# One gather of zero rows between GpSimd's last residual piece and its wait for the patch table

## The chip, the cores and the metric

The kernel runs on one Trainium2 chip, as the same program on 8 cores. Each core has TensorE (PE), VectorE (DVE), ScalarE (ACT), GpSimd (POOL) and SyncE (SP), an on-chip memory of 128 partitions (SBUF), accumulators (PSUM), and 16 DMA engines that move data between SBUF and device memory. The metric is the device time in microseconds (us) of the slowest core. The profile shows one execution on that core.

## What is computed

Two layers on x of shape (4, 128, 48, 48) in float32. The first is a non-local block: 1x1 convolutions, attention over 2304 pixels and 576 pooled keys, another 1x1 convolution with batch normalisation over the whole batch, and a residual. The second is a modulated deformable 3x3 convolution: a 3x3 convolution gives offsets and masks for each pixel and tap, the image is sampled bilinearly at the shifted places, and the samples are multiplied by the weights.

```python
f = jnp.einsum('bcn,bcm->bnm', theta_x, phi_x)
a = jax.nn.softmax(f, axis=-1)
y = jnp.einsum('bnm,bcm->bcn', a, g_x).reshape(B, Ci, H, Wd)
W_y = batchnorm_train(conv1x1(y, Ww, bw), gamma, beta)
x = W_y + x                                              # first layer
...
om = _conv3x3(x, w_off, b_off)                           # offsets and masks
py = hg + ky[None, :, None, None] + off_y
px = wg + kx[None, :, None, None] + off_x
cols = _bilinear_gather(x, py, px) * mask[:, None]       # four corners per tap
out = jnp.einsum('bckhw,ock->bohw', cols, w.reshape(O, C, KK))
...
return jax.nn.relu(out)
```

## The kernel before

Each pair of cores has one image, and each core computes half of its rows (24 of 48, 1152 pixels in 9 chunks of 128). Since batch normalisation needs statistics of the whole batch, every core computes the attention of all four images: 72 tiles of 128 queries. This is TensorE's long stage. ScalarE, VectorE and GpSimd work beside it; GpSimd scales the exponentials of each tile (`a_sb`, L1292).

Then comes the turn to the second layer. The normalised rows with the residual added stand in `xp` in five pieces of ScalarE and VectorE (L879, L1144) and a sixth, the last, that GpSimd does alone (L1326 and L1328). TensorE transposes `xp` in 19 tiles of 128 pixels, in six groups (`TABLE_ENDS`), each group twice: the second time one row lower. ScalarE and VectorE copy the transposes from PSUM to `stage` (L886, L1151), and SyncE stores each group to the patch table in device memory as soon as both copies are there (L408). An entry of the table holds the 128 channels of a pixel and of the pixel below it, so that 2 KB from one entry on hold the four corners of a bilinear sample. Ahead of the entries lie 49 rows of zeros, which SyncE stored from `zeros` near the program's start (`gaps_stored`).

Meanwhile TensorE computes the offsets (L665), and VectorE turns them into indices (`idx`) and weights (`wts`), chunk 0 first. GpSimd then waits for the zero rows, for the six stores (`tab_stored`) and for the indices, and issues 81 gathers (L1341), 9 taps for each of 9 chunks: an indirect DMA in which each of the 128 partitions fetches its 2 KB from the table into `patch`, at the place that `idx` names. VectorE and ScalarE multiply the corners by the weights and add them, TensorE transposes the samples and multiplies them by the weights of the convolution.

The order of the instructions on each engine is written out by hand, and semaphores hold the engines together. `patch` lies in the memory that the attention's tiles held before. The code around the change, GpSimd's last residual piece and what follows it:

```python
pool.tensor_tensor(rows, rows, x_own[...], ALU.add).then_inc(last_ready, 1)
patches = table[:, :].rearrange("r (e i) -> (r e) i", i=1)
pool.wait_ge(gaps_stored, 16)
for g in range(NGRP):
    pool.wait_ge(tab_stored[g], 16)
```

Of the kernel before, what the change touches and what calls it, by code (L numbers as in the profile page):

```python
# [32 lines left out]
U32 = mybir.dt.uint32  # L33
# [11 lines left out]
CH = 128  # L45
# [16 lines left out]
PW = W + 1  # L62
# [44 lines left out]
def deformable_nonlocal(nc, x, w_0, w_off, w_conv, base_in, out):  # L107
    ctx = ExitStack()
    with ctx:
        def sb(name, shape, dt=F32, scope=ctx):  # L110
            return scope.enter_context(nc.sbuf_tensor(name, shape, dt))

        def sem(name):
            return ctx.enter_context(nc.semaphore(name))

        table = nc.dram_tensor("patch_table", [TROWS, 2 * C], F32)
# [11 lines left out]
        stats = sb("stats", [C, UNITS - 1, 6])  # L128
        merged = sb("merged", [C, 3 + 6])
        mv = sb("mv", [C, 2])  # L130
        var2 = sb("var2", [C, 2])
        sd2 = sb("sd2", [C, 2])
        mean_b = sb("mean_b", [C, 1])
# [32 lines left out]
        patch = sb("patch", [CH, NCH, KK, 4, C])  # L166
# [41 lines left out]
        x_loaded = [sem(f"x_loaded{h}") for h in range(len(X_PIECES))]  # L208
        pad_zeroed = sem("pad_zeroed")
        gaps_stored = sem("gaps_stored")  # L210
        pg_done = sem("pg_done")
        pooled = sem("pooled")
        bias_first = sem("bias_first")
# [53 lines left out]
        def x_of(u):  # L267

            src, at = (x_own, u * UN) if u < UPI else (x_rest, (u - UPI) * UN)
            return src[:, at:at + UN]  # L270
# [36 lines left out]
        def x_unit_at(n):  # L307

            b, t = divmod(n, TPI)
            u = t - UPI - 2  # L310
            return UPI * (b + 2) + u if b + 2 < B and 0 <= u < UPI else None

        def rows_of(r0, r1):

            return xp[:, r0 * PW:r1 * PW].rearrange("p (r w) -> p r w", w=PW)[:, :, 1:1 + W]
# [13 lines left out]
        def set_of(n):  # L329

            return next(i for i, (c0, c1) in enumerate(SETS) if c0 <= n < c1)
# [5 lines left out]
        def last_group(n):  # L337

            return max(j for j, g in enumerate(TAP_GROUPS) if g[0] == n)
# [6 lines left out]
        def shared_taps(j):  # L346

            n, _, k0, k1 = TAP_GROUPS[j]
            return 1 if n >= 2 and k1 - k0 > 1 else 0
# [17 lines left out]
        def with_twin(weights):  # L367

            return bass.AP(tensor=weights.tensor, offset=weights.offset,
                           ap=[weights.ap[0], [HALF_AT, 2], [1, M2 // 2]])  # L370
# [46 lines left out]
        def _(pe):  # L417
            pe.wait_ge(w0_loaded, 16)

            def project_phi_g(u):  # L420


                if u < UPI:
                    for h, (u0, _) in enumerate(X_PIECES):
                        if u == u0:
                            pe.wait_ge(x_loaded[h], 16)
                    pe.matmul(projected(u), wpg, x_of(u), start=True, stop=True).then_inc(pg_done, 1)  # L427
                    return
                if u % UPI:
                    pe.wait_ge(pooled, u)  # L430
                else:
                    pe.wait_ge(gw_ready, 1 if u == UPI else len(KEY_PARTS) * (u // UPI))
                pe.wait_ge(w_low, 2)
                pe.wait_ge(x_low, u - UPI + 1)
                project_parts(u, 0).then_inc(pg_done, 1)
# [108 lines left out]
            def turn_key_block(n, k):  # L544

                if k == 0:
                    pe.wait_ge(e_ready, n + 1)
                for part, (k0, k1) in enumerate(KEY_PARTS):
                    if k == k0:
                        bank_left(n, part)  # L550
                tr = turn(n, k)
                if k + 1 in (k1 for _, k1 in KEY_PARTS):
                    tr.then_inc(et_done, 1)
# [729 lines left out]
        @block.gpsimd  # L1283
        def _(pool):
            pool.memset(zeros[:, :], 0.0).then_inc(pad_zeroed, 1)
            pool.memset(merged[:, 0:1], float((UNITS - 1) * UN)).then_inc(count_set, 1)
            pool.memset(xp[:, :], 0.0).then_inc(pad_zeroed, 1)

            def normalize(n):

                pool.wait_ge(rden_ready, n + 1)
                pool.tensor_scalar(a_sb[:, n % 4, :].rearrange("p (h m) -> p h m", h=2), with_twin(e_sb[:, n % 4, :]),  # L1292
                                   rden[:, n % 4:n % 4 + 1], 0.0, ALU.mult, ALU.add).then_inc(e_ready, 1)

            def low_x(u):

                pool.wait_ge(x_high, u - UPI + 1)
                pool.tensor_tensor(x_lo[:, u % UPI, :], x_of(u), x_hi[:, u % UPI, :].bitcast(F32), ALU.subtract)\  # L1298
                    .then_inc(x_low, 1)


            pool.wait_ge(w0_loaded, 16)
            pool.tensor_copy(pair[:, :].rearrange("p (h o) -> p h o", h=2),
                             ident[0:CI, 0:CI].unsqueeze(1).to_broadcast([CI, 2, CI])).then_inc(pair_ready, 1)
            for which, w in enumerate((wpg, wt)):
                pool.tensor_copy(w_split[:, which, 0, :], w).then_inc(w_high, 1)
                pool.wait_ge(w_high, which + 1)
                pool.tensor_tensor(w_split[:, which, 1, :], w, w_split[:, which, 0, :].bitcast(F32), ALU.subtract)\
                    .then_inc(w_low, 1)


            for u in range(UPI, 2 * UPI - 2):
                low_x(u)
            for n in range(TILES):
                normalize(n)
                if n in (1, 2):
                    low_x(2 * UPI - 3 + n)
                if x_unit_at(n - 2) is not None:
                    low_x(x_unit_at(n - 2))


            r0, r1 = ROW_PIECES[-1]
            rows = rows_of(r0, r1)
            pool.wait_ge(bn_step, BN0_STEPS)
            pool.wait_ge(x1_ready, 2)
            pool.tensor_scalar(rows, rows, bn0[:, 0:1], bn0[:, 1:2], ALU.mult, ALU.add).then_inc(last_affine, 1)  # L1326
            pool.wait_ge(last_affine, 1)
            pool.tensor_tensor(rows, rows, x_own[:, (r0 - 1) * W:(r1 - 1) * W].rearrange("p (r w) -> p r w", w=W), ALU.add)\  # L1328
                .then_inc(last_ready, 1)


            patches = table[:, :].rearrange("r (e i) -> (r e) i", i=1)
            pool.wait_ge(gaps_stored, 16)
            for g in range(NGRP):
                pool.wait_ge(tab_stored[g], 16)
            for j, (n, i, k0, k1) in enumerate(TAP_GROUPS):
                pool.wait_ge(idx_ready, set_of(n) + 1)
                if n >= NCH:
                    pool.wait_ge(corner_step, 2 * (last_group(n - NCH) + 1))
                for k in range(k0, k1):  # L1340
                    pool.indirect_dma_start(  # L1341
                        patch[:, n % NCH, k].rearrange("p j o -> p (j o)"), None, patches,
                        bass.IndirectOffsetOnAxis(ap=idx[:, n * KK + k:n * KK + k + 1], axis=0),
                    ).then_inc(landed[n % NCH][i], 16)
# [59 lines left out]
```

## Time and profile before

| | us |
|---|---|
| median of 3 runs | 350.11 (344.61 to 351.08) |
| the profiled execution | 342.88 |
| its span, first to last instruction, slowest core | 341.1 |
| TensorE busy (matmul) | 262.8 (77%) |
| VectorE busy | 272.2 (80%) |
| ScalarE busy | 189.1 (55%) |
| GpSimd busy | 180.5 (53%) |

Busy shares are averages over two stages. Up to about 205 us TensorE works nearly without pause; from about 209 us on GpSimd issues gathers one after the other, and the others wait for them in turn. What a change near 200 us is worth must be read at the place where the one stage hands over to the other.

In the rows below, times are in us from the span's start unless marked ns; L1341 is line 1341 of the kernel before; `out<-in` names what is written and read; `xN` counts instructions. POOL is GpSimd, DVE is VectorE, ACT is ScalarE, PE is TensorE, SPq and POOLq are the queues of SyncE and GpSimd ahead of their engines. "issue" is time in which an engine waited for nothing that the profile shows.

### The profile page before, as it was taken

The page shows a single profiled execution, that of the slowest core. Times are in us where ns is not written, and L with a number is a line of the kernel's source. Part 1 is how long each engine was busy: PE and PEld are TensorE (multiplying, and loading weights), DVE is VectorE, ACT ScalarE, POOL GpSimd, SP SyncE. Part 2 cuts the span into 40 slices and gives each one's busy share as a digit, 9 for nine tenths or more (in the row PEclk, how much of TensorE's full clock was granted, in tenths as well). Part 3 has the DMA queues.
Part 4 walks back from the last instruction along what each step waited for, and adds up shares of the span by engine and source line. Part 5 has one row for each costly group of instructions (what it writes and reads, how often), then busy time and mean ns, then how long its engine had stood idle before and what let it go on. Part 6 is the DMA issues. An engine that isn't in the chain of part 4 may idle for free.

```text
span 341.1 us, 4910 instructions; the slowest of 8 cores (338.7 to 341.1 us)
## 1 busy us (share of the span) xinstructions
PE 262.8 (77%) x1507; PEld 213.0 (62%) x1507; DVE 272.2 (80%) x582; ACT 189.1 (55%) x474; POOL 180.5 (53%) x185
## 2 busy tenths in 40 slices
PE   2999999999999999999999998951122751319575
PEld 1467988999888998889999786340111330104354
DVE  0589999899999999999999677779995585757664
ACT  1377799877897768878888471020222242232253
POOL 5236257432375332224344024787788887878870
PEclk9999999999999999999999999965555767556979
DMA  7365010000100001000000054656555566565561
GB/s 197 117 202 168 4 35 2 3 0 4 35 0 2 0 3 24 13 0 2 1 3 0 0 200 155 188 161 187 161 167 160 173 168 201 158 197 171 162 198 55
DMA packets 10113, 31.34 MB, mean 92 GB/s; under 512 B 1719, under 2 KB 2664, under 8 KB 10088
## 3 DMA queue, kind: packets, MB, share of 16 engines
q0 software_dynamic: 6480, 21.24, 21.8%
q1 hardware_dynamic: 3608, 9.80, 9.5%
q8 instruction: 12, 0.20, 0.2%
q14 instruction: 13, 0.11, 0.1%
HBM read 27.02 MB, written 3.13 MB: 88 GB/s over the span
## 4 chain that ended last, share of the span: by engine, by line
PE 47%; POOL 26%; issue 10%; DVE 8%; DMA 4%; ACT 3%; POOLq 1%; SPq 0%; DVEq 0%; ACTq 0%
POOL patch L1341 26%; PE ps L577 15%; PE ps L509 10%; PE ps L501 9%; DVE e_lo L1060 2%; DMA x_own<-in_x 2%; PE ps L440 2%; PE ps L427 2%; DVE nmax L1042 2%; PE ps L481 1%; PE ps L642 1%; PE ps L442 1%; PE ps L441 1%; PE ps L625 1%; DMA patch<-patch_table,idx 1%
## 5 line engine op out<-in xcount | busy, mean ns | idle before, releaser
L1341 POOL DMA_INDIRECT patch<-patch_table,idx x81 | 98.7, 1219 | 34.1 <-issue 24.4
L1292 POOL TENSOR_SCALAR a_sb<-e_sb,rden 128x640 f32<-128x640 f32 x72 | 57.9, 804 | 90.8 <-DVE rden L1050 90.7
L825 ACT ACTIVATE e_hi<-ps 128x256 fp32r<-128x256 f32 (+1 forms) x144 | 59.8, 438 | 23.5 <-PE ps L509 20.5
L1060 DVE TENSOR_TENSOR e_lo<-ps,e_hi 128x256 fp32r<-128x256 f32 (+1 forms) x144 | 65.4, 482 | 5.5 <-ACT e_hi L825 3.8
L509 PE MATMUL ps<-w,a_sb 128*128 128x128 f32 x360 | 66.8, 274 | 0.5 <-DVE e_lo L1060 0.4
L692 PE MATMUL ps<-w,samp 128*128 128x128 f32 x81 | 21.6, 392 | 57.1 <-DVE samp L1258 56.8
L1245 DVE TENSOR_TENSOR patch<-patch,wts 128x512 f32<-128x512 f32 (+2 forms) x29 | 39.2, 1351 | 25.4 <-DMA patch<-patch_table,idx 25.4
L912 ACT ACTIVATE patch<-patch,wts 128x128 f32<-128x128 f32 x64 | 20.4, 389 | 62.6 <-DMA patch<-patch_table,idx 62.6
L692 PEld LDWEIGHTS ps<-w,samp 128*128 128x128 f32 x81 | 13.2, 194 | 67.0 <-DVE samp L1258 66.1
L1042 DVE TENSOR_REDUCE nmax<-ps 128x1 f32<-128x576 f32 x72 | 53.9, 749 | 0.9 <-PE ps L501 0.4
L813 ACT ACTIVATE e_sb<-ps,nmax 128x576 f32<-128x576 f32 x72 | 53.2, 739 | 2.5 <-DVE nmax L1042 2.4
L501 PE MATMUL ps<-phi,theta 128*128 128x288 f32 x288 | 53.1, 306 | 0.3 <-DVE theta L990 0.2
L509 PEld LDWEIGHTS ps<-w,a_sb 128*128 128x128 f32 x360 | 45.8, 140 | 6.1 <-issue 3.2
L577 PE MATMUL ps<-e_hi,gw_hi 128*128 128x384 f32 x120 | 44.7, 372 | 0.7 <-DVE stats L1069 0.6
L501 PEld LDWEIGHTS ps<-phi,theta 128*128 128x128 f32 x288 | 42.9, 188 | 2.5 <-DVE theta L990 0.8
L701 PE MATMUL ps<-cols,wd 128*128 128x128 f32 (+1 forms) x90 | 29.8, 477 | 8.7 <-ACT cols L923 8.6
L577 PE MATMUL ps<-e_hi,gw_lo 128*128 128x384 f32 x96 | 34.3, 357 | 0.0
L577 PE MATMUL ps<-e_lo,gw_hi 128*128 128x384 f32 x120 | 30.4, 353 | 0.0
L1253 DVE TENSOR_TENSOR sides<-patch 128x1024 f32<-128x1024 f32 (+2 forms) x29 | 26.2, 903 | 5.1 <-ACT patch L912 2.7
L701 PEld LDWEIGHTS ps<-cols,wd 128*128 128x128 f32 x90 | 17.8, 253 | 15.9 <-ACT cols L923 7.4
L1298 POOL TENSOR_TENSOR x_lo<-x_rest,x_hi 128x384 fp32r<-128x384 f32 x18 | 18.0, 1004 | 15.3 <-ACT x_hi L795 14.9
L577 PEld LDWEIGHTS ps<-e_hi,gw_hi 128*128 128x128 f32 x120 | 22.6, 188 | 2.7 <-issue 1.0
(112 smaller groups left out, 374.2 us busy)
## 6 DMA issues: line engine op xcount, KB each, us to landing
x_rest<-in_x SPq DMA_DIRECT2D x6, 576.0 KB, 8.7
patch<-patch_table,idx POOLq DMA_INDIRECT x81, 3.8
patch_table<-stage SPq DMA_DIRECT2D x3, 384.0 KB, 2.5
patch_table<-stage SPq DMA_DIRECT2D x2, 512.0 KB, 3.1
phi<-phi SPq DMA_DIRECT2D x3, 288.0 KB, 3.0
x_own<-in_x SPq DMA_DIRECT2D x1, 576.0 KB, 8.0
wd<-in_w_conv SPq DMA_DIRECT2D x1, 576.0 KB, 10.0
x_own<-in_x SPq DMA_DIRECT2D x1, 384.0 KB, 6.1
```

Source lines behind the costliest of these rows:

```text
L501: return pe.matmul(ps[:, F_BANK[n % 2] + h, 0:MH], theta[:, u, c * CH:(c + 1) * CH], phi[:, u // UPI, part, h * MH:(h + 1) * MH], start=(p ...
L509: return pe.transpose(ps[:, turned_bank(n, part), col:col + CH], a_sb[:, n % 4, at:at + CH], ident)
L577: mm = pe.matmul(attended(u)[:, c0 * CH:c1 * CH], w[:, u // UPI, k, :], e[:, u % 2, k, c0 * CH:c1 * CH], start=(i == 0), stop=(i == len(TE ...
L692: tr = pe.transpose(ps[:, col_bank(n, i), (k - k0) * CH:(k - k0 + 1) * CH], samp[:, n % NCH, k, :], ident)
L701: mm = pe.matmul(ps[:, bank, span], wd[:, k, :], cols[:, u % 2, k, span], start=(k == 0), stop=(k == KK - 1))
L813: act.activation(e_sb[:, n % 4, :].rearrange("p (h m) -> p h m", h=2), ps[:, F_BANK[n % 2]:F_BANK[n % 2] + 2, 0:MH], ACT.Exp, bias=nmax[:, ...
L825: act.activation(e_hi[:, u % 2, k0:k1, span], ps[:, turned_bank(n, part), 0:(k1 - k0) * CH].rearrange("p (k n) -> p k n", n=CH), ACT.Copy) ...
L1042: dve.tensor_reduce(nmax[:, n % 4:n % 4 + 1], ps[:, F_BANK[n % 2]:F_BANK[n % 2] + 2, 0:MH], AX.XY, ALU.max, negate=True).then_inc(nmax_rea ...
L1060: dve.tensor_tensor(e_lo[:, u % 2, k0:k1, span], ps[:, turned_bank(n, part), 0:(k1 - k0) * CH].rearrange("p (k n) -> p k n", n=CH), e_hi[: ...
L1245: dve.tensor_tensor(products, products, wts[:, t0:t0 + 4 * taps].unsqueeze(2).to_broadcast([CH, 4 * taps, C]), ALU.mult)\
L1292: pool.tensor_scalar(a_sb[:, n % 4, :].rearrange("p (h m) -> p h m", h=2), with_twin(e_sb[:, n % 4, :]), rden[:, n % 4:n % 4 + 1], 0.0, AL ...
L1341: pool.indirect_dma_start(patch[:, n % NCH, k].rearrange("p j o -> p (j o)"), None, patches, bass.IndirectOffsetOnAxis(ap=idx[:, n * KK + ...
```

## The change

GpSimd writes one column of zeros, `no_index`, at the start of its program. Between its last residual piece and the wait for the table's stores it makes one gather with these indices from the 49 zero rows ahead of the table, into the first tap's place of `patch`, and waits until it has landed. The first real gather later overwrites that place; nobody reads what the added one brought. The added gather waits for the store of the zero rows and for the memset.

```diff
+        no_index = sb("no_index", [CH, 1], U32)
...
+        index_zeroed = sem("index_zeroed")
+        path_open = sem("path_open")
...
             pool.memset(xp[:, :], 0.0).then_inc(pad_zeroed, 1)
+            pool.memset(no_index[:, :], 0).then_inc(index_zeroed, 1)
...
             patches = table[:, :].rearrange("r (e i) -> (r e) i", i=1)
             pool.wait_ge(gaps_stored, 16)
+            pool.wait_ge(index_zeroed, 1)
+            pool.indirect_dma_start(patch[:, 0, 0].rearrange("p j o -> p (j o)"), None,
+                                    table[0:PW, :].rearrange("r (e i) -> (r e) i", i=1),
+                                    bass.IndirectOffsetOnAxis(ap=no_index[:, 0:1], axis=0)).then_inc(path_open, 16)
+            pool.wait_ge(path_open, 16)
             for g in range(NGRP):
                 pool.wait_ge(tab_stored[g], 16)
```

The order of GpSimd's instructions, at the end of the attention stage and where the gathers begin, before (in brackets what an instruction waits for):

```order
L1292 TENSOR_SCALAR a_sb<-e_sb,rden 128x640 [waits rden_ready] x38
L1326 TENSOR_SCALAR xp<-xp,bn 128x6x48 [waits x1_ready,bn_step]
L1328 TENSOR_TENSOR xp<-xp,x_own 128x6x48 [waits last_affine]
L1341 DMA patch<-patch_table,idx 128x512 [waits tab_stored3,tab_stored4,tab_stored2,tab_stored5,tab_stored1,idx_ready,tab_stored0,gaps_stored]
L1341 DMA patch<-patch_table,idx 128x512 x3
L1341 DMA patch<-patch_table,idx 128x512 [waits idx_ready]
```

The same place of GpSimd's program with the change; lines are those of the changed kernel, where L1330 and L1332 are the last residual piece and L1350 the gathers:

```order
L1296 TENSOR_SCALAR a_sb<-e_sb,rden 128x640 [waits rden_ready] x38
L1330 TENSOR_SCALAR xp<-xp,bn 128x6x48 [waits x1_ready,bn_step]
L1332 TENSOR_TENSOR xp<-xp,x_own 128x6x48 [waits last_affine]
L1339 DMA patch<-patch_table,no_index 128x512 [waits index_zeroed,gaps_stored]
L1350 DMA patch<-patch_table,idx 128x512 [waits tab_stored3,tab_stored4,tab_stored2,tab_stored5,tab_stored1,idx_ready,tab_stored0,path_open]
L1350 DMA patch<-patch_table,idx 128x512 x3
L1350 DMA patch<-patch_table,idx 128x512 [waits idx_ready]
```

One gather stands ahead of the first real one, which now waits for `path_open` in place of `gaps_stored`; all other rows keep their order.

The start of GpSimd's program, before:

```order
L1285 MEMSET zeros 49x256
L1286 MEMSET merged 128x1
L1287 MEMSET xp 128x2578
L1303 COPY pair<-w 64x128 [waits w0_loaded]
L1306 CAST w_split<-w 128x128
```

and with the change:

```order
L1288 MEMSET zeros 49x256
L1289 MEMSET merged 128x1
L1290 MEMSET xp 128x2578
L1291 MEMSET no_index 128x1
L1307 COPY pair<-w 64x128 [waits w0_loaded]
L1310 CAST w_split<-w 128x128
```

The memset of `no_index` stands between that of `xp` and the wait for the first weights. The order on the other four engines is unchanged. The new tensor also moves every tensor that is allocated behind it, `patch`, `stage` and `idx` among them, to a later place in each partition.

## Rows read from the trace of the kernel before

**Rows 1.** Spans of the cores and mean granted TensorE clock; the slowest core.

```profile
core 6: 341.1 us, clock 0.874
```

**Rows 2.** The chain that ended last, shares of the span by engine (page).

```profile
PE 47%; POOL 26%; issue 10%; DVE 8%; DMA 4%; ACT 3%; POOLq 1%; SPq 0%; DVEq 0%; ACTq 0%
```

**Rows 3.** Costliest groups (page): count | busy, mean ns | idle before, releaser.

```profile
L1341 POOL DMA_INDIRECT patch<-patch_table,idx x81 | 98.7, 1219 | 34.1 <-issue 24.4
```

**Rows 4.** The chain in order of time, around the first gather: start, us, what.

```profile
204.71 0.57 DVE stage L1151
...
205.34 2.52 DMA patch_table<-stage
...
207.98 0.04 POOLq L1337
208.02 0.80 issue
208.81 1.15 POOL patch L1341
...
210.27 0.95 POOL patch L1341
```

**Rows 5.** Timeline of GpSimd: start, us, what, idle before.

```profile
198.36 0.77 POOL L1328 TENSOR_TENSOR xp<-xp,x_own 128x288 f32<-128x288 f32 x1
...
217.78 1.97 POOL L1341 DMA_INDIRECT patch<-patch_table,idx  x1 [0.30 <-issue]
```

**Rows 6.** Stretches: busy time of each engine, granted clock, DMA share, GB/s.

```profile
201.00:205.50 4.50, 4.01 (x34) 3.09 (x33) 2.13 (x5) 2.07 (x6) 0.00 (x0) 1.00 0.98 393
205.50:206.06 0.56, 0.56 (x6) 0.49 (x6) 0.35 (x2) 0.18 (x1) 0.00 (x0) 1.00 0.29 115
206.06:207.30 1.24, 1.24 (x12) 1.06 (x11) 1.07 (x6) 0.00 (x0) 0.00 (x0) 1.00 0.79 317
...
208.81:210.60 1.79, 1.37 (x12) 0.98 (x11) 0.76 (x5) 0.33 (x1) 1.48 (x2) 1.00 0.02 5
```

**Rows 7.** GpSimd's DMA queue (packets, MB, share of 16 engines); landing of line 1341.

```profile
q0 software_dynamic: 6480, 21.24, 21.8%
...
DMA to landing us min/median/max: 3.3/3.8/5.2
```

**Rows 8.** VectorE's multiply of 2048 elements: one in the timeline; its group.

```profile
216.65 2.29 DVE L1245 TENSOR_TENSOR patch<-patch,wts 128x2048 f32<-128x2048 f32 x1 [0.72 <-DMA patch<-patch_table,idx]
...
L1245 DVE TENSOR_TENSOR patch<-patch,wts 128x2048 f32<-128x2048 f32 x4 | 9.1, 2286 | 1.9 <-DMA patch<-patch_table,idx 1.9
```

**Rows 9.** Timeline of VectorE and TensorE near 200 us.

```profile
198.41 1.23 DVE L1144 TENSOR_TENSOR xp<-xp,x_own 128x480 f32<-128x480 f32 x1 [0.27 <-ACT xp L879]
...
200.03 0.54 DVE L1144 TENSOR_TENSOR xp<-xp,x_own 128x384 f32<-128x384 f32 x1
200.49 0.68 DVE L1151 COPY stage<-ps 128x512 f32<-128x512 f32 x1
...
201.90 0.95 PE L642 MATMUL ps<-w,xp 128*128 128x128 f32 x6
```

**Rows 10.** The gathers' group on other cores, 3 and then 1.

```profile
L1341 POOL DMA_INDIRECT patch<-patch_table,idx x81 | 97.2, 1199 | 31.2 <-issue 21.3 <-DMA patch_table<-stage 9.6 <-DVE idx L1204 0.3
...
L1341 POOL DMA_INDIRECT patch<-patch_table,idx x81 | 100.7, 1243 | 31.3 <-issue 21.6 <-DMA patch_table<-stage 9.7
```

**Rows 11.** Timeline: VectorE's reciprocal and the scaling of GpSimd that waits for it.

```profile
185.07 0.15 DVE L1050 RECIPROCAL rden<-den 128x1 f32<-128x1 f32 x1
...
185.32 0.81 POOL L1292 TENSOR_SCALAR a_sb<-e_sb,rden 128x640 f32<-128x640 f32 x1 [0.72 <-DVE rden L1050]
```

**Rows 12.** Timeline of GpSimd at the program's start.

```profile
0.98 0.09 POOL L1286 MEMSET merged<- 128x1 f32 x1
...
4.25 0.28 POOL L1303 COPY pair<-w 64x128 f32<-64x128 f32 x1 [0.99 <-DMA w<-in_w]
```

## Prediction

> **What bounds the kernel now.** I read the spans of the cores first: core 6 is the slowest with 341.1 us, and its trace is used throughout [rows 1]. Then the chain that ended last: TensorE holds 47% of it and GpSimd 26% [rows 2]. These are two stages, one after the other. Up to about 205 us TensorE carries attention and the building of the patch table; after that GpSimd issues 81 gathers, and the group of that line shows 98.7 us of busy time and 34.1 us of idle time ahead of them, of which 24.4 are the short gaps between one gather and the next (80 gaps, 0.30 each) and 9.7 one long wait for the table's stores [rows 3]. So from the first gather to the last GpSimd never pauses for anybody, and a microsecond by which the first gather starts earlier or later should move the end by the same microsecond.
>
> What releases that first gather is read from the chain in order of time [rows 4]. VectorE copies the last piece of the table out of PSUM (204.71 to 205.28), the last store is issued at 205.34 and lands 2.52 later, at 207.86. GpSimd's queue passes its two last waits by 208.02, then comes a piece of 0.80 that the profile calls issue, and the first gather starts at 208.81 and takes 1.15. The second one starts at 210.27 and takes 0.95. GpSimd's last work ahead of this, the residual addition, ended at 198.36 + 0.77 = 199.13 [rows 5]. The change works in this hole of 8.7 us between 199.13 and 207.86.
>
> **The change part by part.** *The memset* of 128x1 stands behind three others at the start of GpSimd's program; one of this size takes 0.09, and GpSimd then idles 0.99 for the first weights [rows 12]. It costs nothing; without that cover it would cost 0.09. *The new tensor* takes 4 bytes in each partition and moves those allocated behind it; their shapes and the order of their accesses stay. I take 0 for this; a bound from both sides comes with the stalls below. *The two new waits* ahead of the added gather are long fulfilled, and a wait in GpSimd's queue shows as 0.04 [rows 4]; the removed place of the wait for the zero rows is no loss either.
>
> *The added gather itself*: it can start between 199.13 + 0.30 = 199.43 (the gap behind a gather) and 199.13 + 0.04 + 0.80 = 199.97 (the gap the first gather shows today). From issue to landing a gather takes 3.3 to 5.2, 3.8 in the middle [rows 7]. So it lands at about 203.8, at the latest at 205.2, and the wait behind it ends at least 2.7 us ahead of the table's last store (207.86). Behind that wait stand all 81 gathers, but they can't start any earlier than the store allows. Time on the path: 0. Its cover is the wait for the stores; without it the whole 3.8 to 5.2 plus a start would count.
>
> *What it may give*: today's first gather is dearer than a later one in two places: 0.80 ahead of it instead of 0.30, and 1.15 instead of 0.95. If both are the price of making a first gather, the change moves them into the hole and gives 0.50 + 0.20 = 0.70. If both belong to any gather that follows a wait, it gives 0, because the wait for the stores remains. No row shows a second gather behind a real wait. An ordinary instruction of GpSimd behind a wait starts quickly: VectorE's reciprocal ended at 185.07 + 0.15 = 185.22 and the scaling began at 185.32, 0.10 later [rows 11]. That speaks for a gather-specific dispatch of 0.80, which is hidden behind the running gather later and can't be hidden behind a wait. I therefore leave the 0.50 where it is and take the 0.20 of the longer first gather as the gain: -0.20, bounds 0 and -0.70.
>
> *What it may cost: the DMA engines.* Between 201.00 and 205.50 they are busy with the stores to 0.98, and then 0.29 to 206.06, when the last store's data begin [rows 6]. The first gather of today started at 208.81, and up to 210.60 the DMA share is 0.02, so data follow 1.79 behind the start. The added gather's data would move from about 201.2 to 201.8 on, right into that full stretch. Its size there: all gathers took 21.8% of 16 engines' span, 0.218 x 341.1 / 81 = 0.92 us of every engine for one gather [rows 7]. The backlog's work ends at 205.50 + 0.29 x 0.56 = 205.66 today, so at 206.58 with the gather in it; the last store's data then start 206.58 - 206.06 = 0.52 later. Its landing, and the first gather, follow. I take +0.52; bounds 0 (the gather slips into idle places) and +0.92 (nothing is absorbed). The Trainium skill states the same against this change in "DMA: Bandwidth & Descriptors", section "Issuing engines are not separate DMA queues": transfers from any queue run on the same 16 engines and interleave; by that rule the gather and the stores share as worked out here, and no run so far shows a gather beside a store.
>
> *VectorE beside the gather.* GpSimd's addition at 198.36 to 199.13 lengthened VectorE's addition next to it: 1.23 for 480 elements, where 384 took 0.54 [rows 9]. If the added gather, 199.97 to 201.12, held VectorE's addition at 200.03 in the same way, that would end at 201.66 and the copy behind it (0.68) at 202.34, and TensorE's transposes, which start at 201.90 and need that copy, would be 0.44 late, and with them the last store. But the rows of the gather stage tell otherwise: a multiply of 2048 elements that began at 216.65 beside running gathers took 2.29, and all four of that shape have a mean of 2.286 [rows 8]. The gather that began at 217.78 was the one to wait: it took 1.97, 0.81 beyond the multiply's end (216.65 + 2.29 = 218.94) [rows 5, 8]. So VectorE can delay the added gather a little, inside the hole, and I take 0 for the other direction, bound +0.44. The Trainium skill, "SBUF — State Buffer", section "SBUF: two separate sides", states that VectorE with two SBUF inputs and a GpSimd instruction that reads SBUF hold the shared port exclusively, whichever starts first. By that rule the sum would be 0.44 higher; the trace agrees in one direction (the waiting gather, 1.97) and shows none of it in the other (2.29 and 2.286).
>
> **The sum.** -0.20 + 0.52 = +0.32. The profiled execution took 342.88 us (span 341.1 and 1.78 around it), so 343.20. It is quicker than the runs shown: their median is 350.11, and they lie between 344.61 and 351.08. On the median the same sum gives 350.4. Against 2% (7.0 us), about what a measurement of this kernel can tell from no change, this is nothing.
>
> **The rivals.**
> *First use is the price.* The 0.80 and the 1.15 both fall to those of later gathers, and the gather's data slip between the stores: -0.70, so 342.2 in the profiled execution and 349.4 on the median. For it: the first gather alone has 1.15. Against it: the added gather's data meet a stretch at 0.98. This includes nothing that could reach 2%.
> *The change does nothing for the first gather, and the stores pay in full*: +0.92, so 343.8 and 351.0. For it: the stores are the last wait to end, and they are bound by the DMA engines there. Against it: the idle place before 206.06.
> *The zero rows are a single place.* All indices are zero, so 128 partitions read the same 2 KB. If those reads take turns instead of running side by side, the gather lands late and its own wait becomes the last. Shared evenly, each of 16 engines carries 8 of the 128 rows in 0.92, so 0.115 for one; 128 in turn take 14.7 from 201.8 on, to 216.5, which is 8.6 behind the store's landing: 351.5 in the profiled execution, 358.7 on the median, slower by 2.5%. It decides as soon as the gather takes more than 207.86 - 199.97 = 7.9 to land, 2.7 beyond the longest gather seen. Nothing in the trace shows such reads; no row speaks for it.
> *The stalls of the gather stage fall differently.* The gathers' lengths differ by what VectorE does beside them: 97.2 us on core 3, 100.7 on core 1, 98.7 on core 6 [rows 3, 10]. A start that is shifted, or tensors that lie elsewhere, could move core 6 by -1.5 to +2.0: 341.4 to 344.9, or 348.6 to 352.1. This is also my bound for the moved tensors.
>
> **How the numbers follow.** The forecast, a sum within half a microsecond of +0.32: 0.48. First use: 0.22. Stores in full: 0.17. One place: 0.05. Other stalls: 0.05. Something that I don't see and that gives over 2%: 0.03. The forecast, first use, full stores and other stalls all end within 2%: 0.92; slower by more 0.05, faster by more 0.03. The likeliest time is 350.4. What spreads the range is the executions themselves: the quickest one seen less the largest gain is 342.88 - 0.70 = 342.2, the slowest one shown plus the largest cost is 351.08 + 0.92 = 352.0. That leaves out the one place, what I don't see and part of the other stalls.
>
> **What would show it.** In the changed kernel: a gather at 199.4 to 200.0 on GpSimd and a landing before 205.2; the DMA share at 0.9 or more up to about 206.5 and the last store landing near 208.4 instead of 207.86; then still 0.80 of issue, and a first gather of 0.95 instead of 1.15. An issue gap of 0.30 there would show the first rival right; a wait of the first gather for the added one instead of for the store would show the third; a VectorE addition near 200 us that takes over 1 us would show the port. If the gathers' total leaves 97 to 101 us, my view that a shift of the start moves the end one to one is wrong.

## The result and the profile after

The changed kernel takes 350.19 us (median of 6 runs, 346.68 to 361.59), the kernel before in the same comparison 346.75 (6 runs, 343.19 to 351.08). The ratio is 1.0148, 95% interval 1.0109 to 1.0187: slower by about 5 us. Some executions run long whatever the kernel; the ratio leaves them out, and so it is not that of the medians. The loss is less than the 2% at which the text ahead drew its line, and clear of the uncertainty. The profiled execution took 348.62 us.

Spans and page of the changed kernel, the lines that answer to [rows 1, 2, 3]; line 1350 are the 81 gathers:

```profile
core 0: 346.8 us, clock 0.862
...
PE 47%; POOL 27%; issue 10%; DVE 8%; ACT 3%; DMA 3%; POOLq 1%; SPq 0%; DVEq 0%; ACTq 0%
...
L1350 POOL DMA_INDIRECT patch<-patch_table,idx x81 | 99.4, 1227 | 36.8 <-issue 24.4
```

The gathers are as busy as before (99.4 us; 98.7 before), the gaps between them too (24.4). What grew is the one long wait: 36.8 - 24.4 = 12.4, where it was 9.7. A part of the old wait is now spent on the added gather, so this understates it. The list of DMA issues shows where the time goes (KB each, median us from issue to landing):

```profile
patch_table<-stage SPq DMA_DIRECT2D x3, 384.0 KB, 6.9
patch_table<-stage SPq DMA_DIRECT2D x2, 512.0 KB, 8.0
...
patch<-patch_table,no_index POOLq DMA_INDIRECT x1, 8.6
```

The stores of the table took 2.5 and 3.1 before; now 6.9 and 8.0. The same rows of the kernel before, on core 6:

```profile
patch_table<-stage SPq DMA_DIRECT2D x3, 384.0 KB, 2.5
patch_table<-stage SPq DMA_DIRECT2D x2, 512.0 KB, 3.1
```

The added gather itself took 8.6, where the longest of 81 took 5.2 [rows 7]. The chain in order of time, on core 4 (start, us, what), answers to [rows 4]:

```profile
204.78 0.57 DVE stage L1154
...
205.41 7.14 DMA patch_table<-stage
...
212.66 0.04 POOLq L1346
212.70 0.71 issue
213.41 0.95 POOL patch L1350
...
214.66 0.95 POOL patch L1350
```

VectorE's last copy ends as early as before (205.35; 205.28 before), and the store is issued at once. It lands 7.14 later, at 212.55, in place of 2.52. Behind it the first gather is indeed cheaper: 0.71 of issue (0.80 before) and 0.95 long (1.15). GpSimd's timeline on the same core shows where the added gather lies:

```profile
198.43 0.77 POOL L1332 TENSOR_TENSOR xp<-xp,x_own 128x288 f32<-128x288 f32 x1
199.36 1.37 POOL L1339 DMA_INDIRECT patch<-patch_table,no_index  x1 [0.17 <-issue]
213.41 0.95 POOL L1350 DMA_INDIRECT patch<-patch_table,idx  x1 [12.68 <-DMA patch_table<-stage]
```

And the stretches of core 0 (us; then busy time of PE, PEld, DVE, ACT and POOL with counts, granted clock, DMA share, GB/s), to be read beside [rows 6]:

```profile
201.50:202.50 1.00, 1.00 (x13) 0.88 (x12) 0.79 (x2) 0.99 (x3) 0.00 (x0) 1.00 0.67 255
...
203.50:204.50 1.00, 1.00 (x10) 0.63 (x8) 0.56 (x1) 0.35 (x1) 0.00 (x0) 1.00 0.60 45
204.50:205.50 1.00, 0.98 (x7) 0.77 (x6) 0.00 (x0) 0.32 (x1) 0.00 (x0) 1.00 0.92 70
...
206.50:207.50 1.00, 1.00 (x10) 0.86 (x9) 0.86 (x5) 0.18 (x1) 0.00 (x0) 1.00 0.50 102
...
208.50:209.50 1.00, 1.00 (x14) 0.98 (x13) 0.90 (x7) 0.37 (x1) 0.00 (x0) 1.00 1.03 422
```

Before, a share of 0.98 went with 393 GB/s. Now the engines are 0.92 busy and move 70 GB/s: they hold packets that take long and bring little. When the gather has landed (200.12 + 8.6 = 208.7), the stores run at 422 GB/s again, some 4 us late.

One measure serves for all that follows: the time from the end of VectorE's last copy of the table to the start of the first real gather, by core. On core 6 before it is 208.81 - 205.28 = 3.54 (unrounded ends); the mean of the eight cores is 3.44 (3.32 to 3.54), with the change 7.12 (5.77 to 8.43). From the first gather to the end of the span little changed: 131.5 before and 130.8 after, in the mean, and the other kernels below lie between 130.6 and 131.6 (e10 apart). So the mean explains 3.7 us of the 5. The rest belongs to the slowest core, which is what is timed, and it is not taken apart as firmly: with the change the cores' stages differ by 2.7 us, where they differed by 0.2. In the two profiled executions the slowest cores are 6 before and 0 after, and the span grew by 5.7: 4.3 from this stage (3.54 to 7.84), 0.8 from a last copy that ended later (205.28 to 206.08), 0.6 from the gathers behind it. The longest stage of all, 8.43 on core 2, is not on the slowest core.

### The profile page after: what moved, and what is told of

Its sections match the earlier page's. It is cut to its first block, busy times and chain, and to the rows that moved or that the text cites. A ratio compares the mean times of both kernels' runs of the same rounds, so it can differ in the third digit from the quotient of the medians.

```text
span 346.8 us, 4913 instructions; the slowest of 8 cores (339.5 to 346.8 us)
## 1 busy us (share of the span) xinstructions
PE 263.1 (76%) x1507; PEld 214.8 (62%) x1507; DVE 271.3 (78%) x582; ACT 189.0 (55%) x474; POOL 182.8 (53%) x187
## 4 chain that ended last, share of the span: by engine, by line
PE 47%; POOL 27%; issue 10%; DVE 8%; ACT 3%; DMA 3%; POOLq 1%; SPq 0%; DVEq 0%; ACTq 0%
POOL patch L1350 27%; PE ps L580 15%; PE ps L512 9%; PE ps L504 9%; DMA x_own<-in_x 2%; DVE e_lo L1063 2%; PE ps L668 2%; PE ps L443 2%; PE ps L430 2%; DVE nmax L1045 1%; PE ps L484 1%; PE ps L645 1%; PE ps L445 1%; PE ps L444 1%; PE ps L628 1%
## 5 line engine op out<-in xcount | busy, mean ns | idle before, releaser
L1350 POOL DMA_INDIRECT patch<-patch_table,idx x81 | 99.4, 1227 | 36.8 <-issue 24.4
L695 PE MATMUL ps<-w,samp 128*128 128x128 f32 x81 | 22.8, 411 | 62.3 <-DVE samp L1261 62.0
L1248 DVE TENSOR_TENSOR patch<-patch,wts 128x512 f32<-128x512 f32 (+2 forms) x29 | 39.2, 1350 | 30.9 <-DMA patch<-patch_table,idx 30.6
L695 PEld LDWEIGHTS ps<-w,samp 128*128 128x128 f32 x81 | 14.2, 205 | 71.8 <-DVE samp L1261 66.8
L704 PEld LDWEIGHTS ps<-cols,wd 128*128 128x128 f32 x90 | 18.9, 273 | 14.3 <-issue 6.3
```

The lines of the kernel that those rows point to most:

```text
L695: tr = pe.transpose(ps[:, col_bank(n, i), (k - k0) * CH:(k - k0 + 1) * CH], samp[:, n % NCH, k, :], ident)
L704: mm = pe.matmul(ps[:, bank, span], wd[:, k, :], cols[:, u % 2, k, span], start=(k == 0), stop=(k == KK - 1))
L1248: dve.tensor_tensor(products, products, wts[:, t0:t0 + 4 * taps].unsqueeze(2).to_broadcast([CH, 4 * taps, C]), ALU.mult)\
L1350: pool.indirect_dma_start(patch[:, n % NCH, k].rearrange("p j o -> p (j o)"), None, patches, bass.IndirectOffsetOnAxis(ap=idx[:, n * KK + ...
```

## The experiments

Two theories. **A, the place:** all 128 partitions read the same 2 KB (all indices are zero), these reads take turns, and while they wait they hold the DMA engines that the stores need. **B, the meeting:** any gather beside the stores costs this. The moved tensors are a third. The measure, in us, over the eight cores of one profiled execution of each kernel:

| kernel | added gather | copy to first gather, mean (range) | ratio to before |
|---|---|---|---|
| before | none | 3.44 (3.32 to 3.54) | |
| changed | one place, 2 KB each | 7.12 (5.77 to 8.43) | 1.0148 [1.0109, 1.0187] |
| e1_memset | none, tensors moved | 3.37 (3.31 to 3.47) | 0.9971 [0.9927, 1.0016] |
| e2_spread | 2 KB from element 64p | 4.40 (3.86 to 4.65) | 1.0026 [0.9978, 1.0075] |
| e4_ownrows | own 2 KB of x | 4.43 (4.24 to 4.61) | 1.0027 [0.9991, 1.0064] |
| e7_onex | one place, in x | 6.95 (5.32 to 8.07) | 1.0130 [1.0036, 1.0223] |
| e9_twice | one place, two gathers | 11.09 (9.38 to 13.01) | |
| e8_step16 | 2 KB from element 16p | 4.28 (3.84 to 4.67) | |
| e5_narrow | one place, 64 bytes each | 4.60 (4.06 to 5.42) | |
| e10_narrow_spread | 64 bytes from element 64p | 3.35 (3.25 to 3.59) | |
| e3_early | one place, before the stores | 3.36 (3.24 to 3.46) | |
| e6_early_spread | from element 64p, before the stores | 3.30 (3.22 to 3.42) | 0.9980 [0.9947, 1.0014] |

Where no ratio stands, too few executions were timed for an interval, and the verdict goes by the stage alone. Kernels that should be alike in it (before and e1, e2 and e4, the changed one and e7) differ by 0.03 to 0.17 in the mean.

**e1_memset: the moved tensors alone.**

```diff
-            pool.wait_ge(index_zeroed, 1)
-            pool.indirect_dma_start(patch[:, 0, 0]..., no_index ...).then_inc(path_open, 16)
-            pool.wait_ge(path_open, 16)
```

> The memset and the new tensor stay, the added gather and its wait go. If the moved tensors cost the time (the placement in the partitions changes landing or the stalls of the gather stage): 1.01 to 1.02 of the kernel before, with stores that still land 2.5 to 3.4 us after their issue. If the gather costs it, by whatever way: 0.997 to 1.003, last store landing about 2.5 us after issue, the first gather with 0.80 of issue ahead and 1.15 long, as before.

Ratio 0.9971, with 1 inside its interval, and the first gather as before. The chain of e1, on core 0:

```profile
208.16 0.80 issue
208.95 1.15 POOL patch L1345
```

So the tensors' places and the memset cost nothing that shows; the gather does.

**e2_spread and e4_ownrows: the same bytes, not from one place.**

```diff
-            pool.memset(no_index[:, :], 0).then_inc(index_zeroed, 1)
+            pool.iota(no_index[:, :], [[0, 1]], base=0, channel_multiplier=64).then_inc(index_zeroed, 1)
```

> The same gather, at the same place in the program, but partition p reads from element 64p on, so that the 128 reads are spread over 34 KB of the zero rows in place of one place of 2 KB. If reads of one place take turns (theory A): the gather's landing falls from 5.5 to 9.1 us to about 4 us, the stores land within 4 us again, time 0.998 to 1.004 of the kernel before. If any gather beside the stores costs this (theory B): landing and time as in the changed kernel, 1.011 to 1.019. Values between would mean that the nearness of the reads counts, not only the same place.

For e4 the multiplier is 2304 and the source `x[0].rearrange("c (n i) -> (c n) i", i=1)`.

> The same gather at the same place of the program, but from the core's input x: partition p reads the first 2 KB of channel p, 128 places 9 KB apart that nobody shares. Theory A: landing about 4 us (3.3 to 5.2 plus what sharing with the stores costs), time 0.999 to 1.004, with 0.5 us of later last store as forecast. Theory B: landing 5.5 to 9 us and 1.011 to 1.019 as with the changed kernel. If e2 stays slow and this is quick, it is the zero rows' neighbourhood to the stores and not the single place.

The chain of e2 on core 4, and two stretches of its core 0:

```profile
204.69 0.57 DVE stage L1154
...
205.32 3.69 DMA patch_table<-stage
...
209.17 0.71 issue
209.88 0.95 POOL patch L1350
```

```profile
203.50:204.50 1.00, 1.00 (x9) 0.77 (x7) 0.01 (x1) 0.07 (x1) 0.00 (x0) 1.00 1.04 422
204.50:205.50 1.00, 0.51 (x5) 0.32 (x3) 0.71 (x2) 0.68 (x2) 0.00 (x0) 1.00 1.02 418
```

The 3.69 stands where the changed kernel has 7.14, and the engines move 422 and 418 GB/s where core 0 moved 45 and 70. The time falls to 1.0026 and 1.0027, neither to be told from 1. The place, then, with a remainder: the gather of 256 KB still makes the stores later. The stage is 4.40, and it ends with a piece of issue that is 0.09 shorter (0.71 for 0.80), so the stores are 4.40 + 0.09 - 3.44 = 1.05 later; 4.43 gives 1.08. The added gather's landing was 4.4 to 5.1 in e2 and 4.6 to 5.2 in e4, rather than the 4 that A expected.

GpSimd's DMA queue carries nothing but the added gather between 196 us and the first real one, so its share of that stretch is the time for which the gather's packets held the engines. On core 2, with the change (196 to 213) and then in e2 (196 to 208.6):

```profile
q0 software_dynamic: 80, 0.26, 20.5%
```

```profile
q0 software_dynamic: 80, 0.26, 6.1%
```

That is 0.205 x 17 = 3.49 us of every engine against 0.061 x 12.6 = 0.77, for the same bytes. In the mean of the cores it is 2.21 (1.01 to 3.58) from one place and 0.76 in e2. The stores' own packets grow too, from 6.22 us of every engine before to 6.71 in e2 and 6.49 with the change. In e2 the two add up to 0.76 + 0.49 = 1.25, about the 1.05 by which the stores are late. With the change they give 2.21 + 0.27 = 2.48, where the stores are 7.12 + 0.09 - 3.44 = 3.77 late; a mean over 16 engines doesn't account for the rest.

**e7_onex: one place that has nothing to do with the table.**

```diff
-                                    table[0:PW, :].rearrange("r (e i) -> (r e) i", i=1),
+                                    x[0].rearrange("c (n i) -> (c n) i", i=1),
```

> All 128 partitions read one place, as in the changed kernel, but the first 2 KB of the core's input x in place of the table's zero rows. If sharing a place is what costs: copy to first gather 6 to 8 us, landing 5.5 to 9 us, time 1.010 to 1.019. If it is the table (reads of the memory that the stores are writing to, beside them): 4.2 to 4.6 as with each partition's own rows of x, and 0.999 to 1.007.

6.95 and 1.0130: as with the zero rows. The landing of the added gather, on core 4 (5.0 in e4):

```profile
DMA to landing us min/median/max: 8.2/8.2/8.2
```

With e4, which reads the same tensor from 128 places (4.43), this leaves the shared place as the only difference.

**e9_twice: the cost doubled.**

```diff
+            pool.indirect_dma_start(patch[:, 0, 1].rearrange("p j o -> p (j o)"), None, ...).then_inc(path_open, 16)
...
-            pool.wait_ge(path_open, 16)
+            pool.wait_ge(path_open, 32)
```

> The gather from one place is made twice, into two taps' places, and both are waited for. If the reads of one place take turns and hold the DMA engines while they wait, the second gather costs what the first did: copy to first gather 10 to 12 us (7.12 and another 3 to 4.5), time 1.022 to 1.032. If the cost is a single stall (the first meeting of gather and stores), 7 to 8 us and 1.012 to 1.019.

11.09: the second gather adds 3.97, and the first had made the stores 3.77 later. The cost is one per gather, not one stall. The last store on core 4:

```profile
205.45 10.19 DMA patch_table<-stage
...
216.49 0.95 POOL patch L1353
```

**e3_early and e6_early_spread: the gather away from the stores.**

```diff
             for n in range(TILES):
                 normalize(n)
                 ...
+            pool.wait_ge(gaps_stored, 16)
+            pool.wait_ge(index_zeroed, 1)
+            pool.indirect_dma_start(patch[:, 0, 0]..., no_index ...).then_inc(path_open, 16)
```

e3 reads one place, e6 from element 64p.

> The gather from one place, unchanged, but issued right behind the last scaling of the attention stage (about 188 us), 10 us ahead of the first store of the table; its wait stays where it is. Theory A (one place takes turns whatever else runs): landing still 5 to 9 us, but over before the stores begin; stores land as before; time 0.996 to 1.002. Theory B (the meeting with the stores is the cause, the place is not): landing 3.3 to 4.5 us, time the same 0.996 to 1.002. The landing tells them apart; the time only shows that stores alone carry the cost. The first real gather should begin 0.71 behind its wait and last 0.95, as in the changed kernel, 0.29 us less than before.

> The spread gather (element 64p), issued behind the last scaling of the attention stage, away from the stores. The landing without stores was 4.4 to 5.8 us with one place; if one place takes turns even without stores, it is 3.3 to 3.9 here, otherwise 4.4 to 5.8 again. Copy to first gather 3.1 to 3.4; what is left of the change is a first gather that starts 0.09 earlier behind its wait and is 0.15 to 0.20 shorter, so 0.3 us, 0.999 of the kernel before: not to be told from 1 with five rounds (0.995 to 1.003).

In both the stores land as before (3.36 and 3.30, with 0.09 less issue in it). The landing tells the theories apart. In e3 on core 2, the added gather's landing, and two stretches with the DMA share and GB/s at the end:

```profile
DMA to landing us min/median/max: 5.8/5.8/5.8
...
189.00:191.00 2.00, 2.00 (x13) 2.00 (x13) 1.52 (x5) 1.67 (x3) 0.10 (x1) 1.00 0.41 55
191.00:193.00 2.00, 2.00 (x12) 1.76 (x11) 1.03 (x3) 0.00 (x0) 0.00 (x0) 1.00 0.51 68
```

and in e6 on core 4:

```profile
DMA to landing us min/median/max: 3.5/3.5/3.5
...
189.00:191.00 2.00, 2.00 (x14) 2.00 (x13) 1.25 (x3) 1.97 (x4) 0.47 (x1) 1.00 0.36 121
191.00:193.00 2.00, 2.00 (x13) 2.00 (x12) 1.17 (x4) 0.06 (x1) 0.00 (x0) 1.00 0.05 18
```

In these stretches the same 256 KB occupy the engines for (0.41 + 0.51) x 2 = 1.84 us from one place and (0.36 + 0.05) x 2 = 0.82 from many, with no store near. Core 2 is the worst of e3: by the queue's own row the mean of the cores is 1.47 (0.87 to 1.88) against 0.81 (0.76 to 0.85). Over the cores the landing is 4.4 to 5.8, a little under the 5 to 9 that A expected, against 3.4 to 3.8. So one place is slower by itself; beside the stores it costs more still (landing 5.5 to 9.1, 2.21 us of the engines). That the reads take turns is a picture that fits this; no run shows their order. The first gather behind its wait took 0.99 to 1.01 here, some 0.05 more than I expected. e6 is the best version of the idea: the first gather starts 0.09 earlier behind its wait and is 0.15 shorter, some 0.2 us in all; its ratio, 0.9980, cannot be told from 1.

**e5_narrow, e10_narrow_spread and e8_step16: bytes, reads and nearness.**

```diff
-            pool.indirect_dma_start(patch[:, 0, 0].rearrange("p j o -> p (j o)"), None,
+            pool.indirect_dma_start(patch[:, 0, 0, 0, 0:16], None,
```

> The gather from one place brings 64 bytes to each partition in place of 2 KB: 128 reads still, of one place still, but a thirty-second of the bytes. Measured by the time from the end of VectorE's last copy of the table to the first real gather, mean of the cores (3.43 us before, 7.12 with the change, 4.40 with the spread rows): if the bytes that one place must give out decide, 3.1 to 3.4 and a time of 0.996 to 1.001; if the number of reads at one place decides, 6 to 7.5 and 1.010 to 1.018.

The result, 4.60, lies between the two forecasts. e10 separates them: the same 64 bytes with the index of e2.

> 64 bytes for each partition, as in the narrow gather, but from element 64p on, so that no two partitions share a byte. The narrow gather from one place had 4.60 from copy to first gather, where 3.1 to 3.4 was to be expected if bytes decided. If one place costs even with small reads: 3.1 to 3.4 here. If 128 small reads beside the stores cost 1.2 us wherever they read: 4.4 to 4.7 here.

The last store of e5 (core 4), then the same of e10 (core 4):

```profile
204.62 4.22 DMA patch_table<-stage
```

```profile
204.32 2.45 DMA patch_table<-stage
...
206.92 0.71 issue
207.63 0.94 POOL patch L1350
```

e10 has 3.35, so 128 small reads from own places do not delay the stores (3.35 + 0.09 - 3.44 = 0.00). From one place they cost 4.60 - 3.35 = 1.25 more, though they bring 8 KB in all. Full reads of 2 KB from one place cost 7.12 - 4.40 = 2.72 more. So the length of the reads counts, but far less than in proportion: 32 times the bytes cost 2.2 times as much. A price for each read whatever its length would fit this; no run varies the number of reads in a gather. (Of e10 only the rows up to the first gather are used: behind it two cores took 145.5 and 155.2 us, the others 127.6 to 133.1, in the one execution that there is.)

e8 is e2 with a multiplier of 16, so that neighbours begin 64 bytes apart and 32 partitions share a byte.

> The gather of the changed kernel with element 16p as the start for partition p: the reads lie 64 bytes apart, in 10 KB in all, so that a byte is asked for by 32 partitions (128 with one place, 8 with the spread of 64p). If the excess of one place over the spread rows (7.12 - 4.40 = 2.7 us of copy to first gather) goes with the number of readers of a byte: about 4.9 to 5.2. If only reads that begin at the very same address take turns: 4.3 to 4.5. If nearness within some KB is enough: 6 to 7.5.

4.28, no more than with the wider spread, and just under the 4.3 to 4.5 expected if only the very same start takes turns. On core 4:

```profile
206.31 3.29 DMA patch_table<-stage
```

Starts 64 bytes apart are enough to be rid of the whole excess.

## Why the prediction was right or wrong

**The range and the side of 2% held, the mechanism forecast did not.** 350.19 lies in the range, because it was wide with the spread of executions. That it is so near the likeliest time, 350.4, is luck: that time was the sum put on a median of 350.11 for the kernel before, which in the comparison has 346.75, so a start too high and a loss too small made up for each other. The forecast for the profiled execution, 343.20, met 348.62. The forecast of +0.32 us was wrong: the loss is about 5 us, beyond every bound given for the likely case.

**The step that failed** is the cost on the DMA engines, "+0.52; bounds 0 [...] and +0.92". It took the mean engine time of the 81 real gathers, 0.92, for the added one. Those read 128 scattered places; this one reads one. Measured, the stores were later by 3.77 in the mean: 1.05 for a gather of this size beside the stores, 2.72 for the single place. The first part, too, is a little above the upper bound of 0.92. For a spread gather the 0.92 was no bad price (0.76 in e2). What the sum left out there is that the stores' own packets take longer beside it (6.71 for 6.22), and it let 0.40 of the 0.92 vanish in idle places. The gather is slowed as well: its landing went from 3.4 to 3.8 (e6) to 4.4 to 5.1 (e2). The Trainium skill's rule that I cited, in "DMA: Bandwidth & Descriptors", section "Issuing engines are not separate DMA queues", agrees with e2 and e4: 1.05 and 1.08 us, from a transfer on another queue.

**The rival "the zero rows are a single place"** named the cause and got 0.05. Its mechanism was mis-sized and misplaced. I let the 128 reads take full turns (14.7 us, to 216.5; on core 2, where it was slowest, it landed 9.1 behind its start) and looked for the damage in the added gather's own wait, with a threshold at 7.9 us of landing. But on core 4 the gather landed at 199.36 + 8.8 = 208.2, well before the store at 212.55: the wait behind it was never the last. The damage goes through the stores, which share the engines with the gather's packets, and it needs no late landing of the gather: on core 7 that landed after 5.5, and the stage still was 5.77. "No row speaks for it" was true of the trace; that all indices are equal stood in the diff, and that no row priced such a read was a reason for a wider bound.

**What held.** The gain on the first gather: I took 0.20 and left the 0.50 of issue with "any gather that follows a wait"; measured 0.20 (1.15 to 0.95) and 0.09 (0.80 to 0.71). So making a first gather early is worth 0.29 us at most, and the rest of the 0.80 stays behind a wait: the added gather, whose waits were long fulfilled, began 0.17 behind the addition. The memset and the moved tensors cost nothing that shows (e1). VectorE beside the added gather was not lengthened; on core 4 the gather ran from 199.36 to 200.73:

```profile
200.10 0.54 DVE L1147 TENSOR_TENSOR xp<-xp,x_own 128x384 f32<-128x384 f32 x1
```

That is the 0.54 of [rows 9], and it is so on all eight cores. Of the exclusive lock on the shared port, which the Trainium skill states in "SBUF — State Buffer", section "SBUF: two separate sides", the trace again shows nothing in this direction. And a microsecond at the first gather was about a microsecond at the end: 131.5 us and 130.8 from there on.

**What stays open.** Why one place holds the engines for so different times with the same program: 1.01 us on core 7, which has the shortest stage (5.77), and 3.49 and 3.58 on cores 2 and 5, which have the longest (8.43 and 8.11). In which part of the memory the reads are held up; the runs show that it is the shared start address that counts, and not the tensor. And by which way the stores lose 3.77 where the mean engine has 2.48 more to do: that some engines are held much longer than others would fit, but is not shown.

## What to carry to other kernels

A transfer that nobody reads still occupies the DMA engines, and whatever shares them on the path pays: price it by the engines' time beside the neighbours it will have, not by its own wait. Of the dummy gathers tried here, those with equal indices were the worst: give each partition an address of its own (64 bytes apart was enough), fetch only a few bytes, and issue them where no transfer is waited for. Before that, look whether the first use costs anything worth hiding; here it was 0.29 us.

## What the runs showed of the hardware that I had not expected

128 reads of 2 KB from one start address held the DMA engines for 1.47 us in the mean of the cores (0.87 to 1.88), from different ones for 0.81, with nothing beside them (e3, e6); beside stores it was 2.21 (1.01 to 3.58, the changed kernel) and 0.76 (e2). There, on core 0, the engines were 0.92 busy at 70 GB/s, and stores that land in 2.5 to 3.1 us took 6.9 to 8.0. Reads that overlap but start 64 bytes apart showed none of it (a stage of 4.28 in e8, 4.40 in e2). The first real gather took 0.20 us longer than a later one, with 0.80 of issue ahead of it; with another gather made before it, the issue was 0.71 and it took 0.95 to 1.01.
